# A two-layer graph network on one core: VectorE's one-hots in another order, and TensorE's propagation rounds written in line

**Profiler page.** How to read it: one execution, slowest core, us unless ns; L and a number is a source line. 1 busy time by engine, 2 the same in 40 slices (tenths; PEclk the granted TensorE clock), 3 DMA queues, 4 the chain that set the end, 5 groups by cost and what they waited for, 6 DMA issues and landing times.

```text
span 1432.2 us, 45037 instructions
## 1 busy us (share of the span) xinstructions
PE 1316.1 (92%) x15085; PEld 955.7 (67%) x15085; DVE 980.9 (68%) x2694; ACT 630.8 (44%) x1084; POOL 808.4 (56%) x818
## 2 busy tenths in 40 slices
PE   3699999999999999999999999999987899899998
PEld 3466555555665665556665566565567799899998
DVE  8667777777777777777776777777746846676564
ACT  5456555555555555555555555555533800000000
POOL 6667777777777777777777777777723100000000
PEclk8599999999999999999999999999975999999999
DMA  5322333333333333323333333333320000000000
GB/s 135 87 55 64 63 63 63 63 63 63 63 64 62 63 64 63 62 63 63 66 64 62 63 63 64 64 62 63 63 32 1 0 3 3 4 4 3 4 3 14
DMA packets 132361, 71.19 MB, mean 50 GB/s; under 512 B 99744, under 2 KB 118823, under 8 KB 132210
## 3 DMA queue, kind: packets, MB, share of 16 engines
q0 software_dynamic: 25088, 38.59, 13.4%
q1 hardware_dynamic: 106438, 31.02, 10.3%
q10 hardware_dynamic: 764, 0.50, 0.1%
HBM read 64.73 MB, written 4.27 MB: 48 GB/s over the span
## 4 chain that ended last, share of the span: by engine, by line
POOL 37%; PE 28%; issue 18%; DMA 8%; DVE 4%; SPq 3%; ACT 1%; POOLq 0%; DVEq 0%; ACTq 0%
POOL work L476 37%; PE psum L1316 19%; DMA work<-q_tab,idx 4%; DMA idx<-idx_d 3%; SPq L377 3%; PE psum L1287 2%; PE psum L1168 2%; PE psum L1195 1%; PE psum L1188 1%; DVE work L971 1%; PE psum L1218 1%; PE psum L1298 1%; PE psum L1209 1%; DVE C L858 0%; PE psum L1155 0%
## 5 line engine op out<-in xcount | busy, mean ns | idle before, releaser
L476 POOL DMA_INDIRECT work<-q_tab,idx x784 | 769.3, 981 | 251.2 <-issue 220.1
L1316 PE MATMUL psum<-sT,C 128*128 128x96 bf16 x6250 | 269.6, 207 | 12.8 <-DVE sT L1056 8.9
L1316 PEld LDWEIGHTS psum<-sT,C 128*128 128x128 bf16 x6250 | 268.8, 98 | 13.6 <-DVE sT L1056 9.4
L609 ACT ACTIVATE work<-psum 128x500 bf16<-128x500 f32 x392 | 230.2, 587 | 91.9 <-PE psum L1218 79.4
L823 DVE TENSOR_SCALAR work<-iota_c,key 128x500 bf16<-128x500 f16 x784 | 245.5, 374 | 0.0
L1218 PE MATMUL psum<-work 128*128 128x500 bf16 x784 | 241.3, 375 | 0.0
L1195 PE MATMUL psum<-work,w2s 64*128 64x512 f32 x392 | 223.8, 651 | 0.0
L1168 PE MATMUL psum<-identb,work 128*64 128x128 bf16 x2352 | 170.6, 223 | 45.9 <-DMA work<-q_tab,idx 42.1
L1209 PEld LDWEIGHTS psum<-work 128*65 128x65 f32 x1568 | 108.9, 140 | 150.7 <-issue 150.1
L1168 PEld LDWEIGHTS psum<-identb,work 128*64 128x64 bf16 x2352 | 140.6, 111 | 94.3 <-DMA work<-q_tab,idx 94.0
L1188 PE MATMUL psum<-w3s,work 128*128 128x64 f32 x1568 | 199.9, 271 | 0.0
(11 more groups left out here) (150 smaller groups left out, 1000.7 us busy)
## 6 DMA issues: line engine op xcount, KB each, us to landing
work<-rel_d SPq DMA_DIRECT2D x196, 96.0 KB
work<-q_tab,idx POOLq DMA_INDIRECT x784
work<-p_tab SPq DMA_DIRECT2D x392, 12.0 KB
idx<-idx_d SPq DMA_DIRECT2D x196, 2.0 KB
sT<-C SPq DMA_DIRECT2D x1, 1000.0 KB, 9.5
q_tab<-work SPq DMA_DIRECT2D x1, 768.0 KB, 4.9
p_tab<-work SPq DMA_DIRECT2D x1, 768.0 KB, 8.9
q_tab<-work SPq DMA_DIRECT2D x1, 432.0 KB, 5.0
```

Source lines behind the costliest of these rows:

```text
L476: G.indirect_dma_start(out=gat[:, q, j, :, :].rearrange("p k f -> p (k f)"), out_offset=None, in_=q_tab, in_offset=bass.IndirectOffsetOnAx ...
L609: A.activation(cst[:, u, :], CP[u][:, 0:PCOLS], ACT.Copy).then_inc(cst_made[u], 1)
L1316: last = T.matmul(banks[n][:, o:o + 3 * FEAT], C[:, b * PITCH + m * P:b * PITCH + (m + 1) * P], y3[tp][:, b, :, :].rearrange("p k f -> p ( ...
```

**Timings so far.**

- time, median of 3 runs: 1423.46 us (1417.68 to 1434.27)
- the profiled execution's own time: 1434.14 us
- its span in the profile: 1432.2 us, mean granted TensorE clock 0.960
- TensorE matmuls busy: 1316.1 us (92%)
- VectorE busy: 980.9 us (68%)
- GpSimd busy: 808.4 us (56%)
- ScalarE busy: 630.8 us (44%)
- chain that ended last, by engine: GpSimd 37%, TensorE 28%, issue 18%, DMA 8%, VectorE 4%
- gathers, first and last start: 32.6 and 1050.2 us
- propagation rounds on TensorE: 1146.0 to 1426.6 us

**Reference program.**

```python
x = x + edge_mlp(relu(layernorm(x)))          # layer 0
x = x + propagate(relu(layernorm(x)))         # layer 1

def edge_mlp(x):                              # j = src, i = dst
    h = relu(concat([x[i], x[j] - x[i]]) @ W1 + b1)
    h = relu(h @ W2 + b2)
    h = relu(h @ W3 + b3)
    m = h @ W4 + b4
    return segment_sum(m, i) / maximum(count(i), 1)[:, None]

def propagate(h):                             # row = src, col = dst
    w = rsqrt(deg[row] * deg[col])            # deg = maximum(count(row), 1)
    out = h
    for _ in range(10):
        out = segment_sum(w[:, None] * out[col], row) * 0.9 + h * 0.1
    return out / gamma
```

**Modification.** On VectorE the one-hots for the node sums (`onehots_s`) go ahead of those for the destination window (`onehots_p`). `onehots_lo` gives its second product to a new function `onehots_hi`, and `onehots_c` makes one of the four scalar one-hots of a batch at a time instead of two. In `step` these four no longer follow one another: the product for the source block and the two additions to `C` stand between them. On TensorE the ten rounds, until now the first, a loop of four passes over two rounds each, and the last, are all written in line; VectorE's own loop over the rounds stays.

```diff
                 V.tensor_tensor(ohL[:, s, :, :], ...)
+
+            def onehots_hi(i, s):
+
                 V.tensor_tensor(ohH[:, s, :, :], ...)
 
-            def onehots_c(i, s, u):
+            def onehots_c(i, s, j):
 
                 kcol = key[:, bass.ds(i, 1), :].rearrange("p o j -> p (o j)")
-                for j in (2 * u, 2 * u + 1):
-                    last = V.tensor_scalar(ohC[:, s, j, :], iota_c[:, :], kcol[:, j:j + 1], None, ALU.is_equal)
-                last.then_inc(ohC_made[u], 1)
+                made = V.tensor_scalar(ohC[:, s, j, :], iota_c[:, :], kcol[:, j:j + 1], None, ALU.is_equal)
+                if j % 2:
+                    made.then_inc(ohC_made[j // 2], 1)
...
                 ahead = loads is not None
+                onehots_s(i, s)
                 if ahead:
                     onehots_p(i + 1, 1 - s, loads)
-                onehots_s(i, s)
                 if later(i, 1):
                     base = bases_for(i)
                 if later(i, 2):
                     add_sums(i - 2, base[0])
                 if ahead:
                     onehots_lo(i + 1, 1 - s)
+                    onehots_c(i + 1, 1 - s, 0)
+                    onehots_hi(i + 1, 1 - s)
+                    onehots_c(i + 1, 1 - s, 1)
                 if later(i, 1):
                     add_count(i - 1, 0, base[1])
                 if ahead:
-                    onehots_c(i + 1, 1 - s, 0)
-                    onehots_c(i + 1, 1 - s, 1)
+                    onehots_c(i + 1, 1 - s, 2)
                 if later(i, 1):
                     add_count(i - 1, 1, base[2])
+                if ahead:
+                    onehots_c(i + 1, 1 - s, 3)
...
             pe.wait_ge(y_set, 1)
-            iteration(0, 0)
-            with pe.Fori(0, (ITERS - 2) // 2) as m:
-                iteration(2 * m + 1, 1)
-                iteration(2 * m + 2, 0)
-            iteration(ITERS - 1, (ITERS - 1) % 2)
+            for t in range(ITERS):
+                iteration(t, t % 2)
```

More of the change, by code:

```diff
@@ L887, in edges @@
                 onehots_lo(0, 0)
-                onehots_c(0, 0, 0)
-                onehots_c(0, 0, 1)
+                onehots_hi(0, 0)
+                for j in range(TILES):
+                    onehots_c(0, 0, j)
                 cleared()
```

**Predicted.** The prediction took GpSimd's gathers to bound the edge phase and TensorE's matmuls the propagation phase. From 1423.5 us it took 11 us for loop returns and 15 us for gather stretch, giving 1398 us, between 1387 and 1416.

**Effect.** The kernel needs nearly the same time, 0.48% less.

| | before | after |
|---|---|---|
| time, median of 20 runs each | 1422.24 us (1416.24 to 1434.27) | 1415.26 us (1405.73 to 1422.75) |
| ratio after to before, 95% interval | | 0.9952 (0.9935 to 0.9970) |
| span of the profiled execution | 1432.2 us | 1420.9 us |
| gather number 40 starts (the first is 0) | 99.5 us | 101.7 us |
| last of the 784 gathers starts | 1050.2 us | 1053.2 us |

About 7 us faster, where 25 us were forecast. The two profiled spans differ by 11.3 us, and their stages say where: the rounds gave 13.4 us (280.5 to 267.1), the first forty gathers lost 2.2 us, the other 744 lost 0.8 us, and the turning of `C` between the last gather and the rounds took 0.9 us less.

What follows compares the result with a forecast made beforehand.

Steps and rivals of the forecast that it cites:

- 11 us from the rounds: Propagation phase on TensorE: pauses at the loop's three returns, 10.07 us plus an estimated 1 us, go when written in line.
- 15 us from the order: Edge phase: most of 21.6 us of gather stretch goes once scalar one-hots are separated, likeliest about 15 us.
- GpSimd paces the edge phase: Edge phase: gathers follow one another 0.30 us apart, waiting for nothing, 723.75 us busy in 950 us; VectorE has slack.
- the returns of TensorE's loop: Propagation phase: the return itself, not VectorE's last step, causes the pauses, all on the path to the end; 11 us.
- the stretch of the gathers would mostly go: Edge phase: gathers meeting four scalar one-hots took 1.19 us against 0.94 us; separating these saves about 15 us.
- moving the additions would be taken up by the waits of ScalarE and TensorE: Edge step: the counts' additions come up to 0.6 us later, which waits in the step should absorb.
- The prediction's own way to a slower end: Edge phase: spread one-hots stretch some 390 gathers by 0.1 us, 39 us against 11 saved: 1451 us; slower given 0.06.

**Why the prediction was right about the rounds and wrong about the one-hots.**

**The main cause.** The change is worth only 7 us of 1422 (ratio 0.9952, 0.9935 to 0.9970) because one half of it gains and the other doesn't. The rounds in line (the loop over TensorE's propagation rounds written out), alone, gave a ratio of 0.9898, some 14 us; the new order of the one-hots, alone, gave 1.0041, some 6 us lost. It gained nothing because the gathers stayed as stretched as they were: summed over the gathers that start between 100 and 1050 us, what they last beyond 0.944 us (the stretch) is 22.9 us before and 23.7 us after. Most of it, 20.0 us before and 12.0 us after, is in gathers that begin while VectorE adds to `C`. The forecast was 1398 us (1387 to 1416): 11 us from the rounds and 15 us from the order; the measured 1415.26 us lies inside that range by less than 1 us, and by luck, as the larger of its two terms didn't come.

**Right: GpSimd paces the edge phase.** The prediction took the edge phase to hang on the gathers, with VectorE in slack. So it is: no two gathers between 100 and 1050 us have more than 0.32 us between them, before or after; without the four scalar one-hots of every batch the last gather still began at 1047.9 us (1050.2 before), while taking most of the stretch out of the gathers, by additions to `C` that read one operand from PSUM, brought it to 1030.3 us.

**Right in its mechanism, small in its size: the returns of TensorE's loop.** The prediction read 11 us of pauses at three returns and took the return itself for their cause, not VectorE's last step, which ends at the same moment. In line the pauses are gone with VectorE's step unchanged. The six rounds around the three returns took 172.5 us before and 159.4 us after, 13.1 us, since TensorE also lost 1.1 to 1.4 us shortly after each restart: as a second pause after the first two, and after the third, behind a pause of 3.16 us, with the granted clock at 0.50 (its 1.2 GHz level) for 3.4 us. A page of the Trainium skill, Runtime: NRT & Kernel Launch, section Instruction fetch mechanics, has a taken branch to a target outside the fetched pages wait for the fetch of that page. The trace agrees with it in what it shows, 4.1 to 4.7 us lost at each return and no pause where the rounds alone are in line; that a fetch fills the pause isn't shown.

**Wrong: the step that says that the stretch of the gathers would mostly go because no two scalar one-hots stand side by side.** The prediction saw a gather of 1.19 us over a run of four scalar one-hots, took the run for the cause, and counted 15 us for it. With these one-hots left out of the steps altogether the gathers were stretched by 22.8 us, as before (22.9 us). What holds a gather is the operation that is under way as it begins, most of all the addition to `C`, a tensor product with both operands in SBUF: a gather that begins up to 0.28 us into one ends as if it had begun 0.28 us after its start. With one operand of the additions in PSUM (and the rounds in line) 162 gathers still began within 0.32 us of an addition's start and none was stretched; the stretch fell to 5.9 us and the time to 0.9785 of before, against 0.9898 with the rounds in line alone. The addition stood in the trace of before, 0.04 us ahead of the gather; the prediction looked at what ran beside the gather's middle and end, and 17 unstretched gathers that overlapped three scalar one-hots, as most of the stretched ones did, were in the same trace.

**Wrong: that moving the additions would be taken up by the waits of ScalarE and TensorE and so cost nothing.** No engine made GpSimd wait for it, but GpSimd keeps its own beat of 1.25 us, and an addition that moves by a fraction of a microsecond leaves the start of one gather and meets that of another. In the median, counted from the start of the product for the source's low part (L812), the first addition of a step went from 0.78 to 1.30 us and cleared the third gather of a batch; the second went the other way, from 2.30 to 1.92 us, and now begins 0.14 to 0.16 us ahead of the fourth gather in 85 of 186 batches. The third meets scalar one-hots instead. So 224 gathers are stretched by 0.10 us in the mean, where it was 146 by 0.15 us. The prediction's own way to a slower end, single one-hots that meet more gathers and stretch each by 0.1 us, came true in part: some 90 gathers carried 6.2 us of it, in place of stretch that had gone and not on top of it. The parts of the new order show that this is a matter of place: with the rounds in line, the swap of the first two one-hots alone gave 0.9820 and a stretch of 7.9 us, the spread of the scalar one-hots alone 0.9890 and 18.0 us, both together 0.9952 and 23.7 us. The swap lets the third gather begin ahead of the first addition; the spread takes the first addition past it, but the second one ahead of the fourth gather.

**What holds a gather, and for how long.** Additions with both operands in SBUF held the gathers by up to 0.26 us, and those with an operand in PSUM, which was f32 instead of bf16 and made them slower (0.65 us), didn't; place, type and speed weren't tried apart. Where a gather came only 0.01 us after an addition it took 0.95 us, and the addition 0.46 us instead of 0.42 us. After the change some 90 gathers that began up to 0.19 us behind a scalar one-hot carried 6.2 us.
**Open.** Why the order alone loses some 6 us (2 to 9) isn't settled. Its profile has the last gather 3.4 us later and the rounds 3.0 us longer, with the same loop, and a turning of `C` that took 9.8 us less. The last is no gain of the order: the code of this stage, but for the last batches' steps, is the same in all eight kernels, and its length goes with TensorE's granted clock. With the clock at 0.50 for 17.1 us of the stage it took 85.0 and 86.0 us, with 34.1 to 37.5 us 90.4 to 92.1 us, and with 47.8 and 51.2 us, after the change and before, 94.9 and 95.8 us. The first forty gathers look alike: gather 40 starts at 95.7 to 97.0 us in the four profiles with the clock at 0.50 for 47.8 us before it, at 99.2 to 100.6 us in the three with 54.6 us, and at 101.7 us after the change, with 58.0 us. Whether VectorE's order has a part in that isn't shown.

**What to carry to other kernels.**

When GpSimd issues gathers on the path to the end, look at which VectorE operation is under way as each gather *begins*, not at what overlaps it, and keep operations with two SBUF operands away from that moment; in this kernel an operand in PSUM helped too. An order chosen by kinds of operations moves such meetings about without removing them: compare the sum of the stretch, gather by gather, before and after. Ahead of crediting a stage's difference between two profiles to a change, compare TensorE's granted clock in that stage. A loop on TensorE can pay at every return, as this one of 1,250 matmuls did; where the trace shows a pause of microseconds there and none in an unbroken stream, writing it in line returns that pause.

**What was not expected of the hardware.**

- An addition of 128x500 elements lasts 0.41 us in the trace but holds a gather only to 0.28 us after its start; the scalar one-hot, 0.34 us long, to 0.19 us. The gather loses less than the operation's length.
- Each return of TensorE's loop over two rounds (1,250 matmuls) cost 4.1 to 4.7 us with what followed it: a second pause 47 matmuls behind two of them (1.14 and 0.90 us), and behind the third a granted clock of 0.50 for 3.4 us. With the new order alone, and the same loop, the clock stood at 0.50 for 3.4 us behind all three, no second pause was longer than 0.20 us, and a return cost 4.8 to 5.0 us. The Trainium skill's page Advanced Engine Details and Errata, section Control Flow Timing, gives a compare-and-branch about 108 ns, so the branch alone isn't the cost.
- After the change TensorE paused for 0.93 us at matmul 305 of the last round. The run with the new order alone, which keeps the loop, paused near there too (matmul 278, 0.92 us); with only the rounds in line, or with the whole change and the window's one-hot first, it didn't, so the longer program isn't shown to be its cause.
